# A spectral-filter, gated-attention and ternary feed-forward decoder layer: padded 128-row products in its opening stage, and a gate cap built on the exponential

## The edit

The features' and biases' factors become 128-row tiles that VectorE and GpSimd fill with zeros first; the loads then write 2 rows, 2 rows and 1 row of them, and ScalarE issues these loads after the fills. The bias product uses a 128-row tile of ones. The column of alternating signs for the Nyquist terms is made on the core, and their products move ahead of the first table's. The 8-byte rows `fsum` become a last column of the second table. Six unused products between the early products go, and two ahead of them. VectorE takes the input's statistics before the folds of the features.

The gates' cap is computed as 15 - 30 / (1 + exp(2x / 15)), so that one function table serves it and what follows. TensorE turns the forget gates to rows before the scores of heads 2 and 3. In attention's last stage the product with the gain goes to GpSimd, the squares are summed tile by tile, VectorE masks the second group of states before it refines the roots, and two of four heads' values come before the transposes of the normalised tokens; two later transposes and some unused products move or go too.

```diff
-    nyq = np.cos(np.pi * m)[:, None]
-    sums = np.concatenate([hc[:, :HALF], hs[:, HALF:], nyq, 0 * nyq], axis=1)
+    sums = np.concatenate([hc[:, :HALF], hs[:, HALF:]], axis=1)
     hs[:, 0] = 0.0
-    diffs = np.concatenate([hc[:, HALF:], hs[:, :HALF]], axis=1)
     tile = lambda a: a.reshape(HALF // P, P, -1).transpose(1, 0, 2)
 
 
     t = np.arange(L)
     full_s = np.sin(2 * np.pi / NFFT * np.outer(t, k)).sum(0)
-    fsum = full_s[HALF:].reshape(2, P).T
+    diffs = np.concatenate([hc[:, HALF:], hs[:, :HALF], full_s[HALF:, None]], axis=1)
...
-        moments = put(pw, "moments", [2, FJ, P])
         midway = put(pw, "midway", [P, 2])
-        fwb = put(pw, "fwb", [2, P])
+        fwb = put(pw, "fwb", [P, P])
         feat = put(pw, "feat", [P, FJ, P])
         fold = put(pw, "fold", [P, 2, 2, P])
-        sums = put(pw, "sums", [P, 2, L + 2])
-        diffs = put(pw, "diffs", [P, 2, L])
+        sums = put(pw, "sums", [P, 2, L])
         xn = put(pw, "xn", [P, NT, D])
+        moments = put(pw, "moments", [P, FJ, P])
+        fbz = put(pw, "fbz", [P, ORDER, D])
+        diffs = put(pw, "diffs", [P, 2, L + 1])
...
+            pool.memset(moments[:], 0.0).then_inc(s_blank, 1)
...
+            def gained(t):
+                if t == 0:
+                    pool.wait_ge(s_numa, 1)
+                else:
+                    pool.wait_ge(s_num, t)
+                pool.tensor_tensor(ng[:, t], num[:, t, :, 0:DH], gain1[:].rearrange("p (h e) -> p h e", h=NH), ALU.mult).then_inc(s_ng, 1)
+
             def residual_bias(i):
                 two = slice(2 * i, 2 * i + 2)
                 pool.tensor_tensor(rb[:, two], res3[:, two], b2c[:].unsqueeze(1).to_broadcast([P, 2, D]), ALU.add).then_inc(s_rb, 1)
 
+            gained(0)
+            gained(1)
             inverse_root(5, 2, slice(0, 2))
+            gained(2)
+            gained(3)
...
-            act.dma_start(fwb[:], t_in["f_wb"].rearrange("(a n) -> a n", a=2)).then_inc(s_ldf, 16)
-            act.dma_start(moments[:], c_in["moments"]).then_inc(s_ldf, 16)
+            act.wait_ge(s_blank, 3)
+            act.dma_start(fwb[0:2], t_in["f_wb"].rearrange("(a n) -> a n", a=2)).then_inc(s_ldf, 16)
+            act.dma_start(moments[0:2], c_in["moments"]).then_inc(s_ldf, 16)
+            act.dma_start(fbz[0:1], t_in["f_w2b"].rearrange("o (g r) d -> r (o g) d", r=HID)[0:1, 1:3]).then_inc(s_ldb2, 16)
             act.preload_act_table_set("silu_and_others")
-            act.dma_start(fbrow[:], t_in["f_w2b"].rearrange("o (g r) d -> (o g) r d", r=HID)[1:3, 0].unsqueeze(0)).then_inc(s_ldb2, 16)
-            act.dma_start(fsum[:], c_in["fsum"]).then_inc(s_ldfs, 16)
             for i in range(2):
                 act.wait_ge(s_feat, i + 1)
                 act.activation(feat[:, 2 * i:2 * i + 2], bank[1 + 4 * i][:, 0:HALF].rearrange("p (a n) -> p a n", a=2),
                                ACT.Silu).then_inc(s_silu, 1)
-            act.wait_ge(s_fbp, 1)
-            act.activation(fb2[:], bank[6][:].rearrange("p (o d) -> p o d", o=ORDER), ACT.Copy).then_inc(s_fb2, 1)
-
 
             act.wait_ge(s_midp, 1)
             act.activation(midway[:], bank[2][:, 0:2], ACT.Copy).then_inc(s_mid, 1)
+            act.wait_ge(s_b2p, 1)
+            act.activation(fb2[:], bank[6][:].rearrange("p (o d) -> p o d", o=ORDER), ACT.Copy).then_inc(s_fb2, 1)
...
             magnitudes(1, w2n)
+            act.preload_act_table_set("natural_log_exp_and_others")
             act.activation(identb[:], ident[:], ACT.Copy)
...
-            act.activation(th[:], bank[3][:, 0:NT * 2 * NH].rearrange("p (c n) -> p c n", c=NT), ACT.Tanh, scale=1.0 / CAP).then_inc(s_th, 1)
-            act.preload_act_table_set("natural_log_exp_and_others")
+            act.activation(th[:], bank[3][:, 0:NT * 2 * NH].rearrange("p (c n) -> p c n", c=NT), ACT.Exp, scale=2.0 / CAP).then_inc(s_th, 1)
-            act.preload_act_table_set("natural_log_exp_and_others")
...
-            stay_awake(8, 7)
+            stay_awake(6, 7)
             pe.wait_ge(s_ldf, 32)
             for i in range(FJ):
                 last = pe.matmul(bank[1 + 4 * (i // 2)][:, (i % 2) * P:(i % 2 + 1) * P], moments[:, i], fwb[:], start=True, stop=True)
                 if i % 2:
                     last.then_inc(s_feat, 1)
-            stay_awake(3, 7)
             pe.wait_ge(s_ldb2, 16)
-            pe.wait_ge(s_awake, 2)
-            pe.matmul(bank[6][:], onesrow[0:1, 0:P], fbrow[:].rearrange("p o d -> p (o d)"), start=True, stop=True).then_inc(s_fbp, 1)
-            stay_awake(3, 7)
-
-            pe.wait_ge(s_ldsum, 16)
+            pe.wait_ge(s_ones, 1)
+            pe.matmul(bank[6][:], ones[:], fbz[:].rearrange("p o d -> p (o d)"), start=True, stop=True).then_inc(s_b2p, 1)
             pe.wait_ge(s_sign, 1)
+            pe.wait_ge(s_silu, 1)
+            pe.matmul(bank[2][:, 0:2], feat[:, 1], sign[:, 2:4], start=True, stop=True).then_inc(s_midp, 1)
+            nyquist = bank[1][:, HALF:HALF + 2]
+            pe.matmul(nyquist, feat[:, 1], sign[:, 4:6], start=True, stop=False, skip_group_check=True)
+            pe.wait_ge(s_flip, 1)
             for i in range(2):
                 pe.wait_ge(s_fold, i + 1)
-                last = pe.matmul(bank[0][:], fold[:, 0, i], sums[:, i, 0:L], start=(i == 0), stop=(i == 1))
+                pe.matmul(nyquist, fold[:, 0, i], flip[:], start=False, stop=False, skip_group_check=True)
+
+            pe.wait_ge(s_ldsum, 16)
+            for i in range(2):
+                last = pe.matmul(bank[0][:], fold[:, 0, i], sums[:, i], start=(i == 0), stop=(i == 1))
             last.then_inc(s_fs, 1)
-            pe.matmul(bank[2][:, 0:2], feat[:, 1], sign[:, 2:4], start=True, stop=True).then_inc(s_midp, 1)
 
             pe.wait_ge(s_ident, 1)
             for t in range(NT):
...
                         last.then_inc(s_tp, 1)
             pe.wait_ge(s_lddif, 16)
             for i in range(2):
-                pe.matmul(bank[1][:], fold[:, 1, i], diffs[:, i], start=(i == 0), stop=False, skip_group_check=True)
-            nyquist = bank[1][:, HALF:HALF + 2]
-            for i in range(2):
-                pe.matmul(nyquist, fold[:, 0, i], sums[:, i, L:L + 2], start=False, stop=False, skip_group_check=True)
-            pe.matmul(nyquist, feat[:, 1], sign[:, 4:6], start=False, stop=True, skip_group_check=True).then_inc(s_fs, 1)
+                last = pe.matmul(bank[1][:], fold[:, 1, i], diffs[:, i, 0:L], start=False, stop=(i == 1), skip_group_check=True)
+            last.then_inc(s_fs, 1)
...
-            rows(gi, 6).then_inc(s_rowi, 1)
+            rows(pre[:, :, 0:NH], 6).then_inc(s_rowi, 1)
+            stay_awake(1, 7)
+            pe.wait_ge(s_lsg, 1)
+            rows(lsg[:], 2).then_inc(s_rowf, 1)
+            stay_awake(4, 7)
             scores(2, 3)
-            stay_awake(2, 7)
-            pe.wait_ge(s_lsg, 1)
-            rows(lsg, 2).then_inc(s_rowf, 1)
-            stay_awake(4, 7)
+            stay_awake(3, 7)
             scores(4, 5)
-            stay_awake(4, 7)
+            stay_awake(3, 7)
             scores(6, 7)
...
+            values(2, range(HT, HT + 2))
+            values(3, range(HT, HT + 2))
             tokens_up(0)
-            values(2, second)
-            values(3, second)
+            values(2, range(HT + 2, NH))
+            values(3, range(HT + 2, NH))
...
-                    stay_awake((3, 5)[n - FF_AHEAD], 6)
+                    stay_awake((2, 3)[n - FF_AHEAD], 6)
                 project(n - FF_AHEAD)
 
-            tokens_up(1)
             for n in range(FT - FF_AHEAD, FT):
+                if n == FT - 3:
+                    tokens_up(1)
...
+            dve.memset(fwb[:], 0.0).then_inc(s_blank, 1)
+            dve.memset(fbz[:], 0.0).then_inc(s_blank, 1)
+            dve.memset(flip[:], 0.0)
+            dve.memset(xn[:, 0, 0:P:2], 1.0)
+            own.mark(dve.memset(xn[:, 0, 1:P:2], -1.0))
             dve.memset(onesrow[:], 1.0).then_inc(s_awake, 1)
-            dve.memset(aw2[:].bitcast(F32), 0.0)
-            own.then(dve.memset(mx2[:].bitcast(F32), 0.0))
+            dve.wait_ge(s_ident, 1)
+            dve.wait_ge(own_v, own.n)
+            own.then(dve.tensor_tensor(xn[:, 1, 0:P], xn[:, 0, 0:P], ident[:], ALU.mult))
+            dve.tensor_reduce(flip[:, 0:1], xn[:, 1, 0:P], AX_X, ALU.add).then_inc(s_flip, 1)
...
+            for i in range(2):
+                dve.wait_ge(s_ldx[i], 16)
+                token_stats(0, res, slice(2 * i, 2 * i + 2))
             dve.wait_ge(s_sign, 1)
             dve.wait_ge(s_silu, 1)
...
             for i in range(2):
-                dve.wait_ge(s_ldx[i], 16)
-                token_stats(0, res, slice(2 * i, 2 * i + 2))
-            for i in range(2):
                 normalise(1 + i, 0, res, xn, s_xn, slice(2 * i, 2 * i + 2))
...
-            thf = th[:, :, NH:2 * NH]
-            own.then(dve.tensor_scalar(fone[:], thf, CAP, None, ALU.mult))
```

(76 more changed lines are left out.)

## The computation

```python
# part 1: a long convolution, twice, on layernorm(x)
t = jnp.linspace(0.0, 1.0, Ln)[:, None]
for i in range(2):
    h = silu(t @ f_w1[i].T + f_b1[i]) @ f_w2[i].T + f_b2[i]
    v = _fft_conv(v, h.T) * splits[i + 1]
x = x + out @ W_out.T
# part 2: gated attention on layernorm(x) and the context, 8 heads of 32
pre = gate_in @ ifgate_w.T + ifgate_b
pre = 15.0 * jnp.tanh(pre / 15.0)              # half for the input gate, half for the forget gate
log_fg = log_sigmoid(f_pre)                    # then cumulative sums, running maxima, decays
h = (scores * decays) @ v / denom
x = x + h * rsqrt(mean(h * h) + 1e-6) * gain
# part 3: feed-forward with weights rounded to -1, 0, 1, on layernorm(x)
x = x + relu(y @ Wq1.T + b1) @ Wq2.T + b2
```

## The kernel as it stood

| what | value |
|---|---|
| median time, lowest and highest | 129.24 us, 129.18 to 129.29 |
| profiled execution: its time, span of its slowest core | 127.99 us, 126.2 us (core 6) |
| spans of cores 0 to 7 | 123.3, 123.2, 125.6, 122.1, 126.2, 125.5, 126.2, 123.8 us |
| busy share, core 6 | TensorE 92%, VectorE 67%, ScalarE 43%, GpSimd 24% |
| chain that ended last, by engine | TensorE 78%, VectorE 10%, ScalarE 5% |
| unused products (line 710) in that chain | 8.8% of the span |
| first filter product (line 753) starts: cores 0, 1, 2, 3, 6, 7 | 15.28, 16.48, 14.26, 15.60, 18.70, 17.57 us |
| granted clock, 8.0 to 11.5 us: cores 0, 1, 2, 3, 5 | 0.53, 0.61, 1.00, 0.51, 0.50 |
| granted clock of core 6: 69 to 73.5, 98 to 103, 103 to 108.5 us | 0.66, 0.50, 0.55 |
| core 5's wait for the bias row (line 722) | 1.45 us |
| DMA, issue to landing: both tables of the spectrum, the 8-byte rows `fsum` | 6.8 and 8.5 us, 8.6 us |

### Profiler output for the unedited kernel

One profiled execution on the slowest core, in us unless ns is written; L12 is line 12 of the kernel. 1 busy time (PEld: TensorE's weight loads), 2 busy tenths in 40 slices (PEclk: granted clock), 3 DMA queues, 4 the chain that ended last, 5 costly groups with the idle time before them and its releaser, 6 DMA issues.

```text
span 126.2 us, 1886 instructions; the slowest of 8 cores (122.1 to 126.2 us)
## 1 busy us (share of the span) xinstructions
PE 116.7 (92%) x675; PEld 90.7 (72%) x679; DVE 85.1 (67%) x213; ACT 54.9 (43%) x113; POOL 30.6 (24%) x49
## 2 busy tenths in 40 slices
PE   6999999999999979998999898999995799999990
PEld 2634568768888459986568654699994699699890
DVE  4086079359567969779866669484499847963842
ACT  4111143130532187039533509383663228475960
POOL 4017003022264423305280003472002000205200
PEclk9999999999999999999999679999999555899998
DMA  3989999999102000000000000000000000000022
GB/s 99 158 263 310 371 314 277 311 324 85 9 1 23 0 0 0 5 0 0 0 3 0 0 5 3 0 0 5 3 0 0 0 0 0 0 5 0 0 83 83
DMA packets 7381, 8.64 MB, mean 68 GB/s; under 512 B 2502, under 2 KB 6090, under 8 KB 7372
## 3 DMA queue, kind: packets, MB, share of 16 engines
q1 hardware_dynamic: 6928, 8.45, 24.7%
q0 software_dynamic: 288, 0.07, 0.7%
q10 hardware_dynamic: 156, 0.01, 0.1%
HBM read 8.07 MB, written 0.52 MB: 68 GB/s over the span
## 4 chain that ended last, share of the span: by engine, by line
PE 78%; DVE 10%; ACT 5%; issue 4%; DVEq 0%; ACTq 0%
PE bank L710 9%; PE bank L790 7%; PE bank L1084 6%; PE bank L1097 6%; PE bank L768 6%; PE bank L822 4%; PE bank L806 4%; PE bank L1020 4%; PE bank L753 3%; PE bank L944 3%; PE bank L910 3%; PE bank L833 3%; PE bank L729 3%; PE bank L722 2%; PE bank L716 2%
## 5 line engine op out<-in xcount | busy, mean ns | idle before, releaser
L710 PE MATMUL bank<-awake 128*128 128x512 bf16 x40 | 14.1, 483 | 1.8 <-DVE awake L1128 1.2
L410 POOL TENSOR_TENSOR rstd<-var,half 128x2 f32<-128x2 f32 x6 | 4.6, 762 | 33.4 <-DVE var L1141 33.4
L710 PEld LDWEIGHTS bank<-awake 128*128 128x128 bf16 x44 | 4.3, 115 | 8.9 <-issue 5.6
L1020 PE MATMUL bank<-cv,pmat 128*128 128x33 f32 x64 | 9.7, 304 | 0.7 <-DVE pmat L1472 0.7
L418 POOL TENSOR_TENSOR spec<-prod 128x256 f32<-128x256 f32 x8 | 5.8, 728 | 18.5 <-DVE prod L1222 12.6
L1020 PEld LDWEIGHTS bank<-cv,pmat 128*128 128x128 f32 x64 | 9.3, 226 | 1.1 <-DVE pmat L1472 1.1
L1455 DVE TENSOR_TENSOR ffl<-ff,ffh 128x256 fp32r<-128x256 f32 x16 | 7.1, 464 | 4.2 <-ACT ff L703 4.0
L700 ACT ACTIVATE ffh<-bank,b1c 128x256 fp32r<-128x256 f32 x16 | 7.8, 485 | 4.8 <-PE bank L1097 2.3
L1222 DVE TENSOR_TENSOR prod<-bank,filt 128x512 f32<-128x512 f32 x8 | 5.5, 689 | 6.3 <-ACT filt L523 3.3
L1472 DVE SCALAR_TENSOR_TENSOR pmat<-bank,sc 128x512 f32<-128x512 f32 x8 | 5.5, 688 | 4.5 <-ACT bank L636 2.8
L703 ACT ACTIVATE ff<-bank,b1c 128x256 f32<-128x256 f32 x16 | 7.7, 483 | 0.0
(11 more groups left out here) (216 smaller groups left out, 275.1 us busy)
## 6 DMA issues: line engine op xcount, KB each, us to landing
w1n<-in_w_t_dram SPq DMA_DIRECT2D x1, 1024.0 KB, 15.3
w2n<-in_w_t_dram SPq DMA_DIRECT2D x1, 1024.0 KB, 17.6
win<-in_w_in_t_dram SPq DMA_DIRECT2D x1, 768.0 KB, 9.9
fwd<-table_fwd_dram SPq DMA_DIRECT2D x1, 768.0 KB, 11.1
inv<-table_inv_dram SPq DMA_DIRECT2D x1, 768.0 KB, 12.7
sums<-table_sums_dram SPq DMA_DIRECT2D x1, 514.0 KB, 6.8
res<-in_x_dram SPq DMA_DIRECT2D x2, 256.0 KB, 3.6
diffs<-table_diffs_dram SPq DMA_DIRECT2D x1, 512.0 KB, 8.5
```

The source lines that it names most:

```text
L710: pe.matmul(bank[where][:], awake[:, 0:P], awake[:], start=True, stop=True)
L1020: last = pe.matmul(bank[(4, 5, 6, 2)[c]][:, h * V1:(h + 1) * V1], pmat[:, h, c * P:(c + 1) * P], cv[:, c, h], start=True, stop=True)
```

## Timing with the edit

Run time went up by 2.2%.

The changed kernel takes 130.48 us (median of 11 runs, 129.92 to 130.91); the kernel before, run beside it, takes 129.25 us. The medians lie 1.23 us apart (1.0%), and the ratio of comparable runs is 1.0215, with a 95% interval of 1.0162 to 1.0268: the change made the kernel 1 to 2% slower. The profiled execution took 131.12 us; its cores' spans are 126.8, 127.6, 129.3, 128.3, 126.3, 125.5, 127.7 and 124.6 us.

A forecast was written before the change was run, and what follows sets the result against it. TensorE was taken to bound all three changed places. The slowest cores (126.2 us) gain 3.3 + 0.9 + 1.5 = 5.7 us at best, core 2 only about 1.5 to 2; counting 3.7 us gave 125.5 us, range 123.0 to 128.2.

The forecast's parts named there:

- The features were put at 5.5 us: Opening stage: small loads issued about 1.2 us later, behind larger ones, so the features start at 5.5 us for 4.78.
- The sum: Opening: features 2.0, biases 1.7, small products 1.4, first table 1.8, transposes 1.1, second table 1.9; first filter product about 15.4 us.
- The clock was to rise by 10 us: Opening stage: with full tiles TensorE's clock should rise by 10 us and stay; first table put at 1.8 us.
- Thin products (2 rows, 1 row) hold the clock down: Opening stage: products over 2 rows and 1 row, 2.00 us each, taken as the cause of TensorE's 1.2 GHz rate.
- The gates were to gain 0.9 us: Gates: forget gates' rows start about 1.2 us sooner than 72.63 us; unused products behind them keep some 0.9 us.
- The last stage was to gain 1.5 to 2 us: Attention's last stage: feed-forward part starts 1.5 to 2 us sooner than 102.68 us, part given back by the second half's chain.
- The strongest way to the other side: Opening: small loads land behind large ones at 7 us or later, TensorE idles, clock stays low, drops fall elsewhere: 130.2 us.

## Looking back

### Why the prediction was wrong

The prediction was 125.5 us, 3.7 us faster than before; the kernel took 130.48 us, 1.2 us slower by the medians and 2.15% by the ratio of comparable runs. The main cause of the outcome is that the small loads of the features and the biases came too late. They are issued after the fills, among and behind the large loads of the input and two tables, and their products start at 7.0 to 8.2 us and 8.9 to 11.5 us, where they started at 4.4 to 4.9 and 6.7 to 8.1 us. TensorE idles 3.1 to 4.3 us for the first and takes the first table at its lower rate on all eight cores. Delaying those loads by one wait, with nothing else changed, made the kernel before 3.2% slower; the changed kernel with these loads issued at once, into tiles of their own, was 3.1% faster than the kernel before, and with them sent after the fills but ahead of the tables 2.8% faster. Below, "the filters" is the start of the first filter product, and figures for several cores are medians of the eight, unless said otherwise.

- **The features were put at 5.5 us, 0.7 us later than before: this step failed.** It let an issue 1.2 us later move the start by no more than that. The median start was 7.41 us, 2.7 us later than before. The landing itself moved more: issued at 1.3 us, the 4 KB load was there at 3.75 us (median of the cores, the changed kernel with loads issued at once); issued at 2.42 us, 1.1 us later, at 7.41 us, 3.7 us later. The kernel before showed it: on core 5 its bias row, issued at 1.61 us, was still waited for until 7.7 us, while the two loads issued up to 1.3 us were there by 4.4 us. The changed kernel issues all three later than that row, at 1.84 to 2.70 us.
- **The bias row was not counted at all.** The sum let its product follow the features at once. On five of eight cores it waited 1.0 to 1.3 us for its load, on the slowest core until 11.1 us, and there that load is the longest piece of the chain ahead of the tables (8.39 us).
- **The clock was to rise by 10 us: this failed too, by the late loads.** The first table was put at 1.8 us and took 3.41 to 3.76 us, at the lower rate, on all eight cores. With 16 unused products in place of 6 ahead of the features, six of eight cores kept the clock up and took 1.96 us; the two that waited 2.3 and 2.9 us for the bias row took 3.6. The Trainium skill, "TensorE: Matmul & The Clock Gate", section "What's actually happening", says that the throttled state is the default and activity releases it; these runs agree, 3.6 against 1.96 us for the same instructions. Lateness alone doesn't settle each core, though: with the opening changed and the later parts as before, two of eight cores took 1.96 us after waits of 3.6 and 3.8 us for the features.
- **Thin products (2 rows, 1 row) hold the clock down, full ones let it rise: in keeping with most cores, not proven.** With the loads at the old time and padded products, the first table took 1.96 us on all eight cores and the filters started at 14.1 us (predicted 15.4); with thin products at the same times it took 2.83 to 3.62 us on seven cores of the kernel before, and 1.98 us on one, and 2.66 to 3.62 us on all eight with only the later parts changed. The order and number of the products also differ between the two openings, so the padding is the likely cause and not a proven one.
- **The gates were to gain 0.9 us: half of this step failed.** The forget gates' rows were to start 1.2 us sooner and start 1.1 us sooner behind the filters (53.6 for 54.7 us). But the unused products behind them were to keep 0.9 us of it, and the first decay product comes 0.5 us later (63.1 for 62.6 us). The scores of a pair of heads moved behind the rows, and 20 unused products stand there for 18; the operands are ready 2.3 to 2.8 us before TensorE gets to the decay product, where it was 1.4 to 1.9 us before. With only the later parts changed it came at 61.5 us, but the lower clock cost about half as much in that execution, an estimated 1.7 us for 3.3 ((1 - granted clock) times the stretch from the filters to the decay product), so that isn't the gates' gain.
- **The last stage was to gain 1.5 to 2 us: oversized.** It gained 0.7 us in the whole change. With only the later parts changed it gained 1.8 us (20.3 for 22.1 us), where the lower clock cost an estimated 0.7 us for 1.8 before; the cores it cost least took 20.9 us before and 20.3 us in both changed kernels, 0.6 us less. The wait for masked states (1.49 us) went, and TensorE waited 1.24 us for weighted scores instead, since VectorE does these after the same chain of statistics.
- **The strongest way to the other side was the one that came.** The prediction named small loads landing behind large ones at 7 us or later, with 130.2 us as the time, and gave slower by over 2% a chance of 0.06. The mechanism was seen; its landing time was not read from the bias row of the kernel before, which had it. That the time came so near, 130.2 for 130.48 us, is partly luck: it was given without a sum.

In numbers: the median filter start moved by 3.3 us, from 17.0 to 20.35, and the rest gained 0.85 us. Against the kernel before, seven of whose cores also took the first table largely at the lower rate, most of the 3.3 us is the wait: the features start 2.7 us later. Compared with small loads issued at once (14.1 us), the lateness costs about 6.2 us of the opening; 16 unused products in place of 6 give back 4.0 of that (median 16.3 us), so by a rough estimate two thirds are clock and one third the landing itself.

Open: why the changed opening with the old later parts takes 111.6 us behind the filters instead of 107.5, what sets how long the low stretches behind the filters last, and why single cores leave the pattern of the first table. No run separates these.

### What to carry to other kernels

A small load that the first product needs belongs ahead of every large load, even if its destination must be filled first: load it into a tile of its own, or hold the large loads back for it. When a change moves an issue by a microsecond, read the landing from a load that was already issued at the new moment, not from the load's old time to landing. An early wait of TensorE can cost twice, once as idle time and again as a low clock in what follows, where the same products with their loads in time ran at the higher rate. When work moves ahead of a chain of operands, read afterwards whether those operands now wait for unused products: here they were ready 2.3 to 2.8 us early.

### What the runs showed of the hardware

- Time from issue to the first use of the load, for the same 4 KB: 2.4 to 3.7 us when issued at 1.3 us beside the input's load and 0.4 us ahead of the first table (to ScalarE's copy of it); 4.6 to 5.8 us when issued at 2.42 us, after a table of 512 KB and while a second was being issued; 2.3 to 3.8 us when issued at 2.20 us ahead of them. The Trainium skill, "DMA: Bandwidth & Descriptors", section "Issuing engines are not separate DMA queues", says that DMAs run on the same 16 DMA engines and interleave, whichever engine started them. The runs agree: ScalarE's own queue did not spare its loads the tables that SyncE had issued.
- A granted clock of 1.00 in the records doesn't prove the higher rate in the opening. From 15 to 18.5 us core 2 of the changed kernel is listed at 1.00, while the instructions over the first table take 0.9 us each there and 0.49 us with early loads. Durations of equal instructions tell the rate: the first table's four in 3.62 or 1.96 us.
- With TensorE kept busy ahead of the features, its clock outlasted single waits of up to 1.9 us for the bias row (first table in 1.96 us) and fell on the two cores that waited 2.3 and 2.9 us (3.64 and 3.57 us).
